# A graph network with a routed expert layer: last tile folded into one product, a wait moved, idle products on TensorE

**Profile.** One profiled execution on the slowest core, in us unless ns is written; L12 is line 12 of the kernel. 1 busy time (PEld: TensorE's weight loads), 2 busy tenths in 40 slices (PEclk: granted clock), 3 DMA queues, 4 the chain that ended last, 5 costly groups with the idle time before them and its releaser, 6 DMA issues.

```text
span 2000.2 us, 30299 instructions
## 1 busy us (share of the span) xinstructions
PE 1841.4 (92%) x10800; PEld 1104.3 (55%) x10801; DVE 1103.0 (55%) x2616; ACT 607.9 (30%) x1248; POOL 335.6 (17%) x454
## 2 busy tenths in 40 slices
PE   2769999999899999999999999999999999829996
PEld 1535555556444575445744457444574456629996
DVE  6868888875254552444623446244552556636775
ACT  0134444443211232122421224122241112206664
POOL 1001111110355610000000000000000023234665
PEclk8779999999999999999999999999999999959998
DMA  8940000000443400000000000000000011563543
GB/s 255 336 153 1 1 1 1 1 1 1 140 136 133 132 33 2 1 0 1 1 1 1 1 1 2 1 1 1 1 1 1 11 43 54 208 243 68 92 72 54
DMA packets 73945, 109.44 MB, mean 55 GB/s; under 512 B 11775, under 2 KB 64810, under 8 KB 72517
## 3 DMA queue, kind: packets, MB, share of 16 engines
q1 hardware_dynamic: 50526, 49.36, 7.9%
q0 software_dynamic: 18368, 38.09, 7.7%
q10 hardware_dynamic: 4902, 20.01, 2.5%
HBM read 43.59 MB, written 65.05 MB: 54 GB/s over the span
## 4 chain that ended last, share of the span: by engine, by line
PE 70%; issue 14%; POOL 7%; DVE 5%; ACT 1%; DMA 1%; SPq 1%; POOLq 0%; ACTq 0%; DVEq 0%
PE bank L1552 36%; PE bank L1576 25%; PE bank L1529 4%; PE bank L1602 4%; POOL out L581 3%; POOL slot_in L558 2%; POOL tick L580 1%; DMA x_kept<-x_lo 1%; DVE hot_key L871 1%; ACT stage L1248 1%; DVE st L665 0%; DVE xa L720 0%; POOL rstd L550 0%; PE bank L1481 0%; PE bank L1451 0%
## 5 line engine op out<-in xcount | busy, mean ns | idle before, releaser
L1552 PE MATMUL bank<-adj,r_hi 128*128 128x512 fp8e4 (+4 forms) x2100 | 731.9, 352 | 0.0
L1552 PE MATMUL bank<-adj,r_lo 128*128 128x512 fp8e4 (+4 forms) x2100 | 731.8, 352 | 0.0
L1552 PEld LDWEIGHTS bank<-adj,r_hi 128*128 128x128 f16 x2100 | 205.6, 98 | 188.2 <-issue 1.4
L1552 PEld LDWEIGHTS bank<-adj,r_lo 128*128 128x128 f16 x2100 | 205.6, 98 | 187.0 <-issue 1.1
L772 DVE SCALAR_TENSOR_TENSOR m_lo<-bank,msg_unit,m_hi 128x512 f16<-128x512 f32 (+4 forms) x84 | 57.2, 682 | 299.5 <-ACT m_hi L1182 299.4
L1576 PE MATMUL bank<-x_hi,wht_hi 128*128 128x512 f16 (+4 forms) x504 | 177.3, 352 | 0.8 <-DVE m_lo L772 0.5
L1576 PE MATMUL bank<-m_hi,wct_lo 128*128 128x512 f16 (+4 forms) x504 | 177.3, 352 | 0.0
L1576 PE MATMUL bank<-m_hi,wct_hi 128*128 128x512 f16 (+4 forms) x504 | 177.3, 352 | 0.0
L1576 PE MATMUL bank<-m_lo,wct_hi 128*128 128x512 f16 (+4 forms) x504 | 177.3, 352 | 0.0
L1576 PE MATMUL bank<-x_lo,wht_hi 128*128 128x512 f16 (+4 forms) x504 | 177.3, 352 | 0.0
L1576 PE MATMUL bank<-x_hi,wht_lo 128*128 128x512 f16 (+4 forms) x504 | 177.3, 352 | 0.0
(11 more groups left out here) (292 smaller groups left out, 2906.3 us busy)
## 6 DMA issues: line engine op xcount, KB each, us to landing
slot_in<-fill_rows SPq DMA_DIRECT2D x2, 13520.0 KB, 68.7
ffn_scratch<-pair POOLq DMA_DIRECT2D x32, 512.0 KB, 3.2
ffn_w<-ffn_scratch ACTq DMA_DIRECT2D x8, 2048.0 KB, 15.6
x_rows<-in_L_ffn_W POOLq DMA_DIRECT2D x32, 256.0 KB, 4.0
slot_x<-slot_in SPq DMA_DIRECT2D x30, 260.0 KB, 3.2
xa<-in_x SPq DMA_DIRECT2D x1, 3072.0 KB
x<-in_x ACTq DMA_DIRECT2D x1, 3072.0 KB
out<-x SPq DMA_DIRECT2D x4, 512.0 KB
```

What stands on the lines that cost most here:

```text
L1552: last = mm(bank[f][:, 0:n], r[:, q, f * P:(f + 1) * P], c, start=q == 0 and i == 0, stop=q == NT - 1 and i == len(todo) - 1)
```

**Old kernel.**

| what | before |
|---|---|
| median of 3 runs (lowest to highest) | 2002.0 us (2000.97 to 2004.73) |
| profiled execution: its time, its span | 2001.93 us, 2000.2 us |
| granted TensorE clock, mean of the span (1.00 is 2.4 GHz, 0.50 is 1.2 GHz) | 0.966 |
| TensorE busy | 1841.4 us (92%) |
| VectorE, ScalarE, GpSimd busy | 1103.0, 607.9, 335.6 us |
| TensorE busy from 150 to 300 us, 300 to 400, 400 to 450 | 143.91, 97.44, 49.26 us at clock 1.00 |
| TensorE busy from 850 to 950 us, 950 to 1050, 1050 to 1150 | 100.00, 98.40, 100.00 us at clock 1.00 |
| TensorE busy from 1740 to 1760 us, 1760 to 1780, 1780 to 1800 | 10.50, 4.59, 2.88 us at clock 0.68, 0.50, 0.50 |

**Task.**

```python
x = x + gnn(layernorm(x)); x = x + ffn(layernorm(x))

def gnn(node_feats):                       # 53125 edges src -> dst, with self loops
    for _ in range(6):
        h = maximum(node_feats @ W1.T + b1, 0) @ W2.T + b2
        msg = segment_sum(h[src], dst, num_segments=3125)
        gx, gh = msg @ W_ih.T + b_ih, node_feats @ W_hh.T + b_hh
        r, z = sigmoid(gx_r + gh_r), sigmoid(gx_z + gh_z)
        n = tanh(gx_n + r * gh_n)
        node_feats = (1 - z) * n + z * node_feats

def ffn(x):                                # 8 experts, hidden size 512
    vals, idx = top_k(x @ Wg + bg + bias, 2)
    combine = scatter(softmax(vals), idx)  # the weights of the two chosen experts
    y = relu(x @ F1[e] + fb1[e]) @ F2[e] + fb2[e]      # for every expert e
    return sum over e of combine[e] * y[e]
```

**Modification.**

- Last tile: columns 64 to 127 of the state's last tile repeat its first 64 columns, so that the rows 64 to 127 of `r_hi`'s last tile hold the same nodes once more; VectorE overwrites them with the low part. The rows 64 to 127 of `adj`'s last tile are a copy of its rows 0 to 63, made by one transfer a turn. The sum over edges then takes one product for the last tile in place of two.
- ScalarE waits for `x_kept` ahead of slice 56 in place of slice 0.
- The two stores to `started` on GpSimd are issued ahead of the routing in place of behind it, with another shape.
- In the last routing TensorE also runs 104 products of 512 columns whose results nobody reads, between the routing's own, and waits for one of VectorE's gate operations ahead of the first 8.

In the exact path, which these inputs don't take, loads and sums change accordingly (left out here).

```diff
@@ -64,6 +64,9 @@
 EARLY = sum(max(USE_WIN[u], FUSED_WIN[u]) < NW - 1 for u in range(USES))
 assert EARLY == 10 and USES == 13
 RELU_BUILD = 9
+TWIN = P // 2
+TWIN_COL = (NT - 1) * P
+assert TAIL <= TWIN
 CHUNK_Q = (0, 4, 8, 12, 16, 19, 22, NT)
 GATE_OPS = 9
 XS = 16.0
@@ -321,7 +324,7 @@
         slot_in = nc.dram_tensor("slot_in", (NX * CAP, ROW), F32, kind="Internal").ap()
         ffn_dram = nc.dram_tensor("ffn_scratch", (NX, P, 2, 2, DT * HID), F32, kind="Internal").ap()
         plane_dram = [nc.dram_tensor(f"plane_scratch{i}", (P, NT, ACOLS), F16, kind="Internal").ap() for i in range(2)]
-        started = nc.dram_tensor("started", (TT, P), F32, kind="Internal").ap()
+        started = nc.dram_tensor("started", (TT, NX), F32, kind="Internal").ap()
         x_kept = [nc.dram_tensor(f"x_kept{i}", (P, DT * NPAD), F16, kind="Internal").ap() for i in range(2)]
         bound_dram = nc.dram_tensor("bound_scratch", (2 * P, 2), I32, kind="Internal").ap()
         inputs = sem("inputs")
@@ -403,6 +407,10 @@
             sp.dma_start(bound_dram.rearrange("(t p) b -> p t b", p=P), bound[:]).then_inc(sem("bound_out"), 16)
             sp.wait_ge(sem("bound_out"), 16)
             sp.dma_start(bound_row[:], bound_dram.rearrange("(a p) b -> a (p b)", a=1)).then_inc(sem("bound_in"), 16)
+            for w in range(TURNS):
+                c0, c1 = w * TURN_COLS, (w + 1) * TURN_COLS
+                sp.wait_ge(sem("stage_free"), GROUP // 2 * (w + 1))
+                sp.dma_start(adj[TWIN:P, NT - 1, c0:c1], adj[0:TWIN, NT - 1, c0:c1]).then_inc(sem("adj_twin"), 16)
             slow = read_slow_flag(sp)
             with sp.If(slow > 0):
                 with sp.Fori(0, NSL) as sl:
@@ -558,6 +568,8 @@
                         pool.indirect_dma_start(slot_in[:], bass.IndirectOffsetOnAxis(ap=slot_of[own(w)][0:n, k, t:t + 1], axis=0),
                                                 x2_rows[own(w)][0:n, t, :], None).then_inc(sem(f"scattered{own(w)}"), 16)
 
+            for j in range(TT):
+                pool.dma_start(started[j:j + 1, :], eid[0:1, 0, :]).then_inc(sem(f"y_out{j}"), 16)
             scale(0)
             for w in range(1, NW):
                 scale(w)
@@ -566,8 +578,6 @@
 
             pool.wait_ge(sem("stored"), 16 * (NW + 1))
             pool.wait_ge(sem("tiles_of"), 1)
-            for j in range(TT):
-                pool.dma_start(started[j:j + 1, :].rearrange("a p -> p a"), valid[:], allow_slow_non_contiguous=True).then_inc(sem(f"y_out{j}"), 16)
             counts = [pool.value_load(tiles_of[0:1, e:e + 1], min_val=1, max_val=CAP // TILE) for e in range(NX)]
             done = pool.alloc_register("pool_tiles")
             pool.reg_mov(done, 0)
@@ -712,7 +722,12 @@
                 dve.wait_ge(sem("xt_hi"), u + 1)
                 ins = v.tensor_tensor(x_lo[:, :, 2 * P * u:2 * P * u + m],
                                       bank[2 + u % 2][:, 0:DT * m].rearrange("p (t n) -> p t n", t=DT),
-                                      x_hi[:, :, 2 * P * u:2 * P * u + m], ALU.subtract)
+                                      x_hi[:, :, 2 * P * u:2 * P * u + m], ALU.subtract) if u < USES - 1 else None
+                for h in range(2 if u == USES - 1 else 0):
+                    c0 = TWIN_COL + h * TWIN
+                    ins = v.tensor_tensor(x_lo[:, :, c0:c0 + TWIN],
+                                          bank[2 + u % 2][:, 0:DT * m].rearrange("p (t n) -> p t n", t=DT)[:, :, 0:TWIN],
+                                          x_hi[:, :, c0:c0 + TWIN], ALU.subtract)
                 ins.then_inc(*((sem("xt_lo"), 1) if u < USES - 1 else (sem("state_lo"), NW)))
 
             dve.wait_ge(sem("rstd_ready"), 1)
@@ -762,6 +777,11 @@
 
                 m = min(2, NT - 2 * u)
                 dve.wait_ge(sem(again + "relu_hi"), g + 1)
+                if u == USES - 1:
+                    twin = r_hi[TWIN:P, NT - 1, :]
+                    v.scalar_tensor_tensor(twin, bank[4 + u % 4 if first else 2 + u % 2][TWIN:P, 0:D], 0.0, twin, ALU.max, ALU.subtract)\
+                     .then_inc(sem(again + "relu_lo"), 1)
+                    return
                 v.scalar_tensor_tensor(r_lo[:, 2 * u:2 * u + m, :].rearrange("p t d -> p (t d)"), bank[4 + u % 4 if first else 2 + u % 2][:, 0:m * D], 0.0,
                                        r_hi[:, 2 * u:2 * u + m, :].rearrange("p t d -> p (t d)"), ALU.max, ALU.subtract)\
                  .then_inc(sem(again + "relu_lo"), 1)
@@ -821,8 +841,12 @@
             def state_lo(s, w, again=""):
                 n, c0 = columns_of(s, w, again)
                 dve.wait_ge(sem(again + "state_hi"), NW * s + w + 1)
-                v.tensor_tensor(x_lo[:, :, c0:c0 + n], x_new[:, :, 0:n], x_hi[:, :, c0:c0 + n], ALU.subtract)\
-                 .then_inc(sem(again + "state_lo"), 1)
+                ins = v.tensor_tensor(x_lo[:, :, c0:c0 + n], x_new[:, :, 0:n], x_hi[:, :, c0:c0 + n], ALU.subtract)
+                if w == NW - 1:
+                    m = c0 + n - TWIN_COL
+                    ins = v.tensor_tensor(x_lo[:, :, TWIN_COL + TWIN:TWIN_COL + TWIN + m], x_new[:, :, n - m:n],
+                                          x_hi[:, :, TWIN_COL + TWIN:TWIN_COL + TWIN + m], ALU.subtract)
+                ins.then_inc(sem(again + "state_lo"), 1)
 
             def step_end(s):
                 g = USES * s + USES
@@ -1152,8 +1176,12 @@
             def state_part(u):
                 m = min(2, NT - 2 * u) * P
                 act.wait_ge(sem("xt"), u + 1)
-                a.activation(x_hi[:, :, 2 * P * u:2 * P * u + m], bank[2 + u % 2][:, 0:DT * m].rearrange("p (t n) -> p t n", t=DT),
-                             ACT.Copy).then_inc(sem("xt_hi"), 1)
+                xt = bank[2 + u % 2][:, 0:DT * m].rearrange("p (t n) -> p t n", t=DT)
+                if u < USES - 1:
+                    a.activation(x_hi[:, :, 2 * P * u:2 * P * u + m], xt, ACT.Copy).then_inc(sem("xt_hi"), 1)
+                else:
+                    a.activation(x_hi[:, :, TWIN_COL:TWIN_COL + TWIN], xt[:, :, 0:TWIN], ACT.Copy)
+                    a.activation(x_hi[:, :, TWIN_COL + TWIN:NPAD], xt[:, :, 0:TWIN], ACT.Copy).then_inc(sem("xt_hi"), 1)
 
             act.wait_ge(sem("w_tr"), 1)
             a.activation(w1t[0][:], bank[4][:].rearrange("p (t j) -> p t j", t=DT), ACT.Copy).then_inc(sem("w_hi"), 1)
@@ -1199,7 +1227,11 @@
             def state_hi(s, w, again=""):
                 n, c0 = columns_of(s, w, again)
                 act.wait_ge(sem(again + "gate_ops"), half(s, w, 2) * GATE_OPS + LEAD)
-                a.activation(x_hi[:, :, c0:c0 + n], x_new[:, :, 0:n], ACT.Copy).then_inc(sem(again + "state_hi"), 1)
+                ins = a.activation(x_hi[:, :, c0:c0 + n], x_new[:, :, 0:n], ACT.Copy)
+                if w == NW - 1:
+                    m = c0 + n - TWIN_COL
+                    ins = a.activation(x_hi[:, :, TWIN_COL + TWIN:TWIN_COL + TWIN + m], x_new[:, :, n - m:n], ACT.Copy)
+                ins.then_inc(sem(again + "state_hi"), 1)
 
             def b1_fill(t, u):
                 m = min(2, NT - 2 * u)
@@ -1266,8 +1298,9 @@
                 if w >= 1 and b == 27:
                     state_hi(FIRST, w - 1)
 
-            act.wait_ge(sem("x_kept"), 32)
             for g in range(NSL):
+                if g == 2 * GROUP:
+                    act.wait_ge(sem("x_kept"), 32)
                 evict(g)
                 beside(g // GROUP - 1, g % GROUP)
             gates(FIRST, NW - 2, 0)
@@ -1544,10 +1577,12 @@
                     pe.wait_ge(sem(again + "msg_lo"), half(s, 0, 0) + 1)
                     mm(bank[0][:, 0:2], ones_h[:], ones_h[:, 0:2], start=True, stop=True)
                 if exact:
                 for q in range(q0, q1):
+                    if fused and q == NT - 1:
+                        pe.wait_ge(sem("adj_twin"), 16 * (w + 1))
                     counts = [planes[:, i, q, 0:n] for i in range(2)] if exact else [adj[:, q, c0:c0 + n]]
-                    todo = [(r, c) for c in counts for r in (r_hi, r_lo)]
+                    todo = [(r, c) for c in counts for r in ((r_hi, r_lo) if q < NT - 1 else (r_hi,))]
                     for i, (r, c) in enumerate(todo):
                         last = mm(bank[f][:, 0:n], r[:, q, f * P:(f + 1) * P], c,
                                   start=q == 0 and i == 0, stop=q == NT - 1 and i == len(todo) - 1)
@@ -1781,13 +1817,24 @@
             with pe.If(slow < 1):
                 all_steps(False)
 
+            def spin(count):
+                for i in range(count):
+                    mm(bank[7][:, 0:4 * P], all_ones[:], all_ones[:].rearrange("p (a n) -> p a n", a=1).broadcast_to([P, 4, P]), start=True, stop=True)
+
             columns(NW - 2)
+            pe.wait_ge(sem("gate_ops"), half(LAST, NW - 1, 1) * GATE_OPS + (LEAD + 4))
+            spin(8)
             logits(NW - 2)
             rows(NW - 1)
+            spin(12)
             prefix(NW - 2)
+            spin(16)
             columns(NW - 1)
+            spin(6)
```

(18 more changed lines are left out.)

**After the run.** The edit saved 1.8% of the run time.

The kernel after takes 1965.9 us (median of four, 1964.9 to 1968.6), the kernel before beside it 2002.3 us: a ratio of 0.9819, with a 95% interval of 0.9802 to 0.9836. That is 36.4 us less; the profiled executions differ by 36.1 us (spans 2000.2 and 1964.1 us).

What follows compares the result with a forecast made beforehand. From 100 us on, TensorE was taken as the engine the end waits for. The terms summed as 15.9 + 12.5 + 2.0 - 0.7 = 29.7 us, giving 1972 us; no range was given, only a strongest opposite case of 2019 us.

Steps and rivals of the forecast that it cites:

- Last tile: Sums over edges: one product does the work of two, 84 products fewer at 0.189 us each, 15.9 us on TensorE's path.
- extra copies: Copies that ScalarE and VectorE make beside the last tile's product: at most 0.7 us, taken off the gain.
- Moved wait: ScalarE's first eviction: TensorE's 13.4 us wait for x_kept goes, VectorE then sets the pace; counted as 12.5 us.
- Stores on GpSimd: Two small stores on GpSimd: moving them counted as nothing, since GpSimd's next work waits for the first expert.
- Unread products: Last routing: full clock would save about half of 8.5 us; with products in front, 2 us counted; last 50, nothing.
- The other side, 2019 us: Last routing: 104 unread products stay at half clock, 0.43 us each, 45 us in the chain: 2002 - 28 + 45.

**Why the prediction held, and which terms of it were off.**

The forecast was 1972 us, 29.7 us less than before, from three terms: 15.9 us for the last tile, 12.5 us for the moved wait, 2 us for the unread products, less 0.7 us for extra copies. The kernel took 1965.9 us, 36.4 us less. The main cause of the gain is two removals on the path of the busy TensorE, about 15 us each: one product of 50 in each sum over edges, and the stand at the wait. A third, 5.4 us, was forecast as nothing. That the forecast came as near as 6 us is in part luck: by the traces it had 3.1 us too little for the wait, 5.5 us too little for the stores and 3.5 us too much for the unread products.

- **Last tile, right.** Forecast 15.9 us less 0.7 us for copies, 15.2 us. With the tile again in two products the last gate product came 14.85 us later and the kernel took 1980.9 us. TensorE is the limit there (busy 98 to 100% of the time at full clock), so a product of the sum is worth about its distance to the next, forecast as 0.189 us; 14.85 us for 84 products are 0.177 us each, the copies included. A looped step takes 242.6 us, with two products 245.1 us.
- **Moved wait, mechanism right, size too low.** TensorE's own wait of 13.4 us less a little for VectorE's pace was taken as the price, 12.5 us. The sums over edges started 15.6 us earlier; with the wait put back alone they started 15.2 us later, and the kernel took 1980.5 us. The term left out the clock. From the last products ahead of the wait to the end of the work behind it (nine one-hot products and a group of the first layer) it is 19.3 us in the kernel before, 110.29 to 129.57 us; the same work takes 3.4 us in the kernel after, 110.52 to 113.92 us. The wait is 13.3 us of the difference; the other 2.6 us are the same products at half clock, by estimate 2 us of it behind the stand: six of them take 2.18 us there and 1.18 us in the kernel after. VectorE's pace took nothing off. ScalarE's own idle time of 20.2 us is not the price either: 3.5 us of it are still there.
- **Stores on GpSimd, wrong.** The forecast counted the moved stores as nothing, because GpSimd's next work waits for the first expert in any case. That step failed. The question was who else waits: SyncE's load of the first expert rows waits for the last scatter to land, and the scatter landed later with the stores behind it. With the stores back in their old form and place the load came 12.03 us behind the start of the scatter, for 6.65 us; the kernel took 1972.3 us. In the old place but in the new form it was 6.78 us and 1965.7 us. So the old form, 256 pieces of 4 bytes, one per partition and store, held back the landing; how they do so in the queue these runs don't show.
- **Unread products, not shown to gain.** Forecast 2 us, by a clock that stays up. Without any of them the kernel took 1970.1 us, a ratio to before of 0.9834 (0.9821 to 0.9848) for 0.9819 (0.9802 to 0.9836) with all: the intervals overlap, so a gain of 2 us is neither shown nor excluded. In five traces with the 54 products between the routing's own, the last prefix came 29.65, 29.35, 28.40, 26.74 and 26.39 us behind the last gate product, on average 28.1 us; in three traces without them it was 28.10, 28.11 and 28.11 us. What the full clock gives back in the second logits (1.40 for 2.73 us) is lost where the routing stands behind products at the low clock (12 of them took 5.01 us in the kernel after, 2.75 us in two others). In the kernel after the last 50 end at 1753.0 us, and the experts begin at 1762.5 us at half clock all the same.
- **The other side, 2019 us**, supposed that all products stay at half clock and all stand in the chain. In the kernel after the clock was full from 1732 to 1753 us. The last 50 ran behind the last prefix and ended at 1753.0 us, while the experts' first work waited for its load until 1759.9 us; the 54 before it took 16.4 us but made the way to the last prefix only 1.55 us longer.

1.8 us of the last step are not explained: TensorE's wait there for `slot_of` fell from 1.8 to 0.4 us, and stayed there in all six kernels with a part of the change undone.

**What to carry to other kernels.**

When a wait is moved or removed, its price is more than the time that the limiting engine stood: look at the clock of the work behind it, too. When an instruction is issued behind a transfer on the same queue, ask who waits for that transfer, even if the issuing engine has time. Work that only keeps the clock up can hold back the short chain that queues behind it, and one trace of it says little: compare several.

**What the runs showed of the hardware.**

The clock at which a short batch of products runs differed between traces in which the code at that place is the same. In five kernels the first logits stand behind the same 8 unread products; they took 2.57, 2.57, 2.56, 1.81 and 1.46 us. The Trainium skill, "TensorE: Matmul & The Clock Gate", Part 1: The HAM clock gate, says that the number of slow matmuls at a start differs from run to run of one kernel; these traces fit that, though they are of different kernels.

The experts' first products started at half clock in all eight traces. In three of them (the kernels before and after, and the one with the new stores in the old place) the second tile's products ran at the full clock, and from the load to the end it took 206.9 to 207.2 us. In the other five the second tile began at half clock, and it took 209.1 to 210.8 us. With the wait for `x_kept` put back alone, for example, the clock was full for the four transposes behind the first tile (0.61 us for 1.08 us), and after a stand of 2.8 us the next products ran at half clock again, until 1787.4 us.

A stand of TensorE cost more than its length: in the kernel before, behind 13.4 us of waiting, the granted clock was 0.50 from 124.9 to 129.0 us; with the wait put back alone, the stand was 11.6 us and the same products around it took 5.3 us for 3.2 us in the kernel after.

Stores of one 4-byte number from each of 128 partitions, two of them behind an indirect scatter on GpSimd's queue, delayed that scatter's landing by over 5 us (12.03 us from the scatter's start to the load that waits for it, 6.78 us with the new form in the same place), although GpSimd itself spent only 1.21 us on them.
